# A two-layer kernel with routed experts: weighted rows written by choice and token, and another order of the first loads

## The diff under test

- The routed rows have four more values behind their 256 features: the token's number, the weight of its first choice, the difference between the weights of the second and the first, and the first choice's expert. Rows of the padding carry numbers of spare rows.
- In each block VectorE works out from them where each result row goes (`row_targets`: token number, plus 4,096 for the second choice) and weighs the rows as it takes them from PSUM. GpSimd writes them with two indirect DMAs per block to a table in order of choice and token, in place of the store in block order by SyncE.
- The next targets are worked out when the rows of the block two before have been written (`s_added`), as they share a slot.
- The split of the third weight moves from GpSimd to VectorE.
- At the end SyncE reads the two tables in order, and VectorE adds, gates and adds the residual, four tiles at a time.
- At the start, the first sequence and the first scale and shift are loaded ahead of the other weights, and the scale and shift of the first sequence come from a matmul of their own, straight to all partitions; the other rows go by DRAM as before. The small tables' loads move from ScalarE's queue to GpSimd's. The norm is written over the sequence itself.

The diff, cut:

```diff
+            mod_src = [w.rearrange("(c p) n -> p c n", p=P) for w in (wmod0, wmod1)]
+            for l, c in enumerate((c0, c1)):
+                sp.dma_start(c_rows[:, l, :], c).then_inc(s_loadc, 16)
+            sp.dma_start(stage_mod[0][:, :, 0:2 * E], mod_src[0][:, :, 0:2 * E]).then_inc(s_load_first, 16)
+            for g in range(G):
+                sp.dma_start(X[:, g * TG:(g + 1) * TG, :],
+                             x_dram[0, :, g * TG:(g + 1) * TG, :]).then_inc(s_x, 16)
             for i, (w, _, _) in enumerate(square_weights):
-                sp.dma_start(stage_sq[i], w.rearrange("(o p) i -> p o i", p=P)).then_inc(s_load, 16)
+                sp.dma_start(stage_sq[i], w.rearrange("(o p) i -> p o i", p=P)
+                             ).then_inc(s_load_qkv if i < 3 else s_load, 16)
+                if i == 2:
+                    sp.dma_start(stage_mod[0][:, :, 2 * E:NMOD], mod_src[0][:, :, 2 * E:NMOD]).then_inc(s_loadm, 16)
+                    sp.dma_start(stage_mod[1], mod_src[1]).then_inc(s_loadm, 16)
...
                 if t < BLANKS:
-                    sp.dma_start(routed_dram[t * P:(t + 1) * P, :], blank).then_inc(s_blank, 16)
+                    sp.dma_start(routed_dram[t * P:(t + 1) * P, :], blank[:, t % 2, :]).then_inc(s_blank, 16)
...
-                sp.wait_ge(s_h0, 2 * (b + 1))
+                sp.wait_ge(s_hT0_ps, (b + 1) * G * C)
...
                 row = sp.value_load(table[0:1, 1, bass.ds(k, 1)], min_val=0, max_val=ROWS - BLK)
                 if wait:
                     sp.wait_ge(s_xt, k - 1)
+                    sp.wait_ge(s_meta, k - 1)
...
-            sp.wait_ge(s_wt_sb, len(wt_banks))
-            for g in range(G):
-                load_batch(0, g)
-            for b in range(B + 1):
+            for b in range(1, B + 1):
...
+            sp.wait_ge(s_added, 32 * NBK)
+            for n in range(NG):
+                for k, rows in enumerate((Y1, Y2)):
+                    first = k * B * S + n * GT
+                    sp.dma_start(rows[n // G][:, n % G * TG:(n % G + 1) * TG, :],
+                                 results_dram[first:first + GT, :].rearrange("(t p) e -> p t e", p=P)
+                                 ).then_inc(s_results[n], 16)
...
+            pool.dma_start(bq_col[:, :], bq0.rearrange("(c p) -> p c", p=P), allow_slow_non_contiguous=True).then_inc(s_table, 16)
+            pool.dma_start(bk_col[:, :], bk0.rearrange("(c p) -> p c", p=P), allow_slow_non_contiguous=True).then_inc(s_table, 16)
+            for dst, src in ((bv_row[:, :], bv0), (bo0_row[:, :], bo0), (bo1_row[:, :], bo1), (scale_row[:, :], scale1),
+                             (bqkvu_row[:, 0:E], bq1), (bqkvu_row[:, E:2 * E], bk1),
+                             (bqkvu_row[:, 2 * E:3 * E], bv1), (bqkvu_row[:, 3 * E:4 * E], bu1)):
+                pool.dma_start(dst, src.partition_broadcast(P)).then_inc(s_table, 16)
+            pool.dma_start(convb_row[:, :], conv_b.partition_broadcast(P)).then_inc(s_table, 16)
+            for i in range(H0):
+                rows = slice(D0 * (i % 8), D0 * (i % 8) + D0)
+                pool.dma_start(filt[rows, i // 8, :, :],
+                             conv_w[:, i, :].partition_broadcast(D0)).then_inc(s_table, 16)
...
-            def out_weights_lo(k, s):
-
-                pool.wait_ge(s_w3_hi, k + 1)
-                nc.gpsimd.tensor_tensor(W3_lo[s], W3s[s], W3_hi[s].bitcast(F32), ALU.subtract).then_inc(s_w3_lo, 1)
-
-            def block_split(k, s):
-
-                out_weights_lo(k + 1, 1 - s)
-                weights_lo(k + 2, s, 0)
-                weights_lo(k + 2, s, 1)
+            def send_rows(k, s, after):
+
+                pool.wait_ge(s_yo, k + 1)
+                tick(2)
+                if after:
+                    pool.wait_ge(s_added, 32 * k)
+                    tick(4)
+                nc.gpsimd.drain()
+                for t in range(2):
+                    nc.gpsimd.indirect_dma_start(results_dram[:, :], bass.IndirectOffsetOnAxis(to_row[:, s, t:t + 1], 0),
+                                                 yrow[s][:, t, :], None).then_inc(s_added, 16)
+
+            def block_split(k, s, send, after):
+
+                if send:
+                    send_rows(k - 1, 1 - s, after)
+                for i in range(2):
+                    weights_lo(k + 2, s, i)
 
             for s in range(2):
                 for i in range(2):
                     weights_lo(s, s, i)
-                if s == 0:
-                    out_weights_lo(0, 0)
-            with pool.Fori(0, (NBK - 3) // 2) as pair:
+            block_split(0, 0, False, False)
+            block_split(1, 1, True, False)
+            with pool.Fori(1, (NBK - 3) // 2) as pair:
                 for s in range(2):
-                    block_split(pair * 2 + s, s)
-            block_split(NBK - 3, 0)
-            out_weights_lo(NBK - 1, 0)
-
-            for s in range(2):
-                pool.wait_ge(s_ys[s], 16 * ((NBK + 1 - s) // 2))
-            for n in range(B * T):
-                if n >= RING:
-                    pool.wait_ge(s_fin, n - RING + 1)
-                for k in range(TOP):
-                    at_k = (n // T * TOP + k) * T + n % T
-                    nc.gpsimd.indirect_dma_start(Yg[:, TOP * (n % RING) + k, :], None, expert_dram[:, :],
-                                                 bass.IndirectOffsetOnAxis(
-                                                     place_u[:, at_k:at_k + 1], 0)
-                                                 ).then_inc(s_yg[n % RING], 16)
+                    block_split(pair * 2 + s, s, True, True)
+            block_split(NBK - 3, 0, True, True)
+            for k in range(NBK - 3, NBK):
+                send_rows(k, k % 2, True)
...
+            pe.wait_ge(s_silu_wide, 1)
+            pe.wait_ge(s_load_first, 16)
+            for c in range(C):
+                last = mm(wide[0], silu_wide[:, c, :], stage_mod[0][:, c, 0:2 * E], start=(c == 0), stop=(c == C - 1))
+            last.then_inc(s_first_ps, 1)
+
+            def transpose_weights(banks):
+
+                for i in banks:
+                    if i >= 4:
+                        pe.wait_ge(s_wt_sb, i - 3)
+                    for k, blk in enumerate(wt_banks[i][0]):
+                        last = nc.tensor.transpose(bank[i % 4][:, k * P:(k + 1) * P], blk, ident[:, :])
+                    last.then_inc(s_wt_ps, 1)
+
+            pe.wait_ge(s_load_qkv, 48)
+            transpose_weights(range(3))
+            pe.wait_ge(s_loadm, 32)
             pe.wait_ge(s_silu_sb, 1)
...
-            for i, (blocks, _) in enumerate(wt_banks):
-                if i >= 4:
-                    pe.wait_ge(s_wt_sb, i - 3)
-                for k, blk in enumerate(blocks):
-                    last = nc.tensor.transpose(bank[i % 4][:, k * P:(k + 1) * P], blk, ident[:, :])
-                last.then_inc(s_wt_ps, 1)
+            transpose_weights(range(3, len(wt_banks)))
+            pe.wait_ge(s_wt_sb, len(wt_banks))
...
+            act.wait_ge(s_loadc, 32)
             nc.scalar.activation(silu_rows, c_rows, ACT.Silu).then_inc(s_silu_c, 1)
+            nc.scalar.preload_act_table_set("natural_log_exp_and_others")
             act.wait_ge(s_silu_ps, 1)
             copy(siluT[:, :, :, :].rearrange("p l c b -> p (l c b)"), wide[0][:, 0:2 * C * B]).then_inc(s_silu_sb, 1)
+            act.wait_ge(s_silu_sb, 1)
+            copy(silu_wide[:, :, :], siluT[:, 0, :, 0:1].to_broadcast([P, C, P])).then_inc(s_silu_wide, 1)
+            act.wait_ge(s_first_ps, 1)
+            copy(MODA[:, 0, 0, :], wide[0][:, 0:E]).then_inc(s_first_shift, 1)
...
-                dve.wait_ge(s_moda, 16 * (B + 1))
...
+                dve.wait_ge(s_first_shift, 1)
+                V_.tensor_scalar(MODA[:, 0, 1, :], wide[0][:, E:2 * E], 1.0, None, ALU.add)
...
+                for g in range(G):
+                    meta, tiles = routed[(b * G + g) % 4], slice(g * TG, (g + 1) * TG)
+                    V_.tensor_scalar(meta[:, :, E + 3:E + 4], top[:, 4, tiles].unsqueeze(2), -1.0, float(NX), ALU.mult, ALU.add)
+                    V_.tensor_scalar(meta[:, :, E:E + 1], own_row[:, tiles].unsqueeze(2), float(b * S), None, ALU.add)
...
+                for g in range(G):
+                    meta, tiles = routed[(b * G + g) % 4], slice(g * TG, (g + 1) * TG)
+                    first_w = weights[:, tiles].unsqueeze(2)
+                    V_.tensor_scalar(meta[:, :, E + 1:E + 2], first_w, 1.0, None, ALU.mult)
+                    V_.tensor_tensor(meta[:, :, E + 2:E + 3], weights[:, T + g * TG:T + (g + 1) * TG].unsqueeze(2),
+                                     first_w, ALU.subtract)
...
+            def row_targets(k, s, added):
+
+                if added:
+                    dve.wait_ge(s_added, 32 * k - 32)
+                row = [xrow[s][:, :, E + i:E + i + 1].rearrange("p t i -> p (t i)") for i in range(4)]
```

(247 more changed lines are left out.)

29 lines of the change are left out of this document (removed).

## What the kernel has to compute

```python
mod = (_silu(L0_c) @ L0_wmod).reshape(L0_c.shape[0], 6, 1, -1)
sa, ca, ga, sb, cb, gb = (mod[:, 0], mod[:, 1], mod[:, 2], mod[:, 3], mod[:, 4], mod[:, 5])
...
h = _layernorm(x, axis=-1) * (1 + ca) + sa
x = x + ga * _L0_attn_ref(h, ...)
...
def _L1_ffn_ref(x, Wg, W1, W2, W3):
    xf = x.reshape(-1, C)
    logits = xf @ Wg
    top_w, top_i = jax.lax.top_k(logits, TOP_K)
    top_w = jax.nn.softmax(top_w, axis=-1)
    one_hot = jax.nn.one_hot(top_i, E, dtype=xf.dtype)
    combine = jnp.einsum('nk,nke->ne', top_w, one_hot)
    h = jnp.einsum('nc,ech->enh', xf, W1)
    g = jnp.einsum('nc,ech->enh', xf, W2)
    y = jnp.einsum('enh,ehc->enc', jax.nn.silu(h) * g, W3)
    out = jnp.einsum('enc,ne->nc', y, combine)
    return out.reshape(B, T, C)
...
x = x + gb * _L1_ffn_ref(h, L1_ffn_Wg, L1_ffn_W1, L1_ffn_W2, L1_ffn_W3)
```

## The kernel as it stood

| | |
|---|---|
| time, median of 3 (lowest to highest) | 3,257.0 us (3,254.87 to 3,260.57) |
| the profiled execution | 3,252.35 us |
| its span in the profile | 3,250.6 us |
| PE (matmul) busy | 2,836.3 us, 87% |
| VectorE (DVE) busy | 2,272.7 us, 70% |
| ScalarE (ACT) busy | 1,990.6 us, 61% |
| GpSimd (POOL) busy | 1,983.7 us, 61% |
| DMA traffic | 455.87 MB, mean 140 GB/s |

### Profiler output for the unedited kernel

How to read it: one execution, slowest core, us unless ns; L and a number is a source line. 1 busy time by engine, 2 the same in 40 slices (tenths; PEclk the granted TensorE clock), 3 DMA queues, 4 the chain that set the end, 5 groups by cost and what they waited for, 6 DMA issues and landing times.

```text
span 3250.6 us, 59913 instructions
## 1 busy us (share of the span) xinstructions
PE 2836.3 (87%) x20532; PEld 2202.9 (68%) x20532; DVE 2272.7 (70%) x4087; ACT 1990.6 (61%) x2643; POOL 1983.7 (61%) x1340
## 2 busy tenths in 40 slices
PE   2999998999998999998999996888898985599980
PEld 1777776777775777776777774555565654599980
DVE  2688787787887787887887884576776675355544
ACT  2788785787875887875887873344333333366651
POOL 0699893799891998991998980111121203677766
PEclk8999999999999999999999998999999997799995
DMA  4699999799997998985998995001010001777754
GB/s 137 127 196 197 185 195 181 143 198 185 193 200 149 175 176 148 158 157 106 160 157 150 157 156 143 7 20 39 20 42 24 33 7 39 246 232 231 231 161 147
DMA packets 1219682, 455.87 MB, mean 140 GB/s; under 512 B 1081520, under 2 KB 1192888, under 8 KB 1219392
## 3 DMA queue, kind: packets, MB, share of 16 engines
q1 hardware_dynamic: 1206448, 431.12, 64.2%
q0 software_dynamic: 6752, 19.94, 1.8%
q10 hardware_dynamic: 6192, 1.11, 0.2%
HBM read 114.63 MB, written 68.99 MB: 56 GB/s over the span
## 4 chain that ended last, share of the span: by engine, by line
POOLq 34%; PE 26%; issue 15%; POOL 14%; DVE 4%; ACT 3%; DMA 1%; DVEq 1%; SPq 1%; ACTq 0%
POOLq L627 18%; POOLq L622 11%; POOL split L633 5%; POOL work L621 5%; POOLq L640 3%; PE pv_bank L904 3%; PE score_c L916 3%; PE pv_bank L961 2%; PE score_c L978 2%; POOL work L726 1%; PE pv_bank L1057 1%; PE score_b L1057 1%; PE score_b L1058 1%; PE pv_bank L1059 1%; PE score_b L1059 1%
## 5 line engine op out<-in xcount | busy, mean ns | idle before, releaser
L808 PE MATMUL score_a<-split 128*128 128x512 f32 x2064 | 527.8, 406 | 36.8 <-issue 13.8
L808 PE MATMUL score_b<-split 128*128 128x512 f32 x2064 | 514.5, 398 | 20.0 <-POOL split L633 12.7
L621 POOL TENSOR_SCALAR work<-work,filt_h 128x1024 f32<-128x1024 f32 x180 | 512.4, 2847 | 10.2 <-issue 10.2
L808 PE MATMUL score_c<-split 128*128 128x512 f32 x2016 | 503.0, 399 | 17.4 <-POOL split L633 13.4
L808 PEld LDWEIGHTS score_a<-split 128*128 128x128 f32 x2064 | 383.2, 192 | 117.2 <-issue 37.4
L675 POOL TENSOR_TENSOR work<-work,bqkvu_row 128x1024 f32<-128x1024 f32 x32 | 77.5, 2420 | 594.1 <-ACT work L1154 594.1
L808 PEld LDWEIGHTS score_b<-split 128*128 128x128 f32 x2064 | 375.2, 188 | 94.9 <-issue 14.7
L808 PEld LDWEIGHTS score_c<-split 128*128 128x128 f32 x2016 | 366.3, 188 | 89.8 <-issue 15.4
L823 PEld LDWEIGHTS pv_bank<-V_head,arena 128*128 128x128 f16 x4096 | 227.1, 96 | 135.5 <-issue 130.3
L623 POOL TENSOR_TENSOR hT<-hT,work 128x1024 f32<-128x1024 f32 x128 | 306.2, 2392 | 14.1
L823 PE MATMUL pv_bank<-V_head,arena 128*128 128x49 bf16 x4096 | 281.5, 186 | 2.9 <-DMA arena<-work 2.8
(11 more groups left out here) (299 smaller groups left out, 6613.0 us busy)
## 6 DMA issues: line engine op xcount, KB each, us to landing
work<-in_L_ffn_W_dram SPq DMA_DIRECT2D x117, 512.0 KB, 4.6
routed_rows_scratch<-KV SPq DMA_DIRECT2D x288, 128.0 KB, 2.7
work<-routed_rows_scratch SPq DMA_DIRECT2D x39, 256.0 KB, 4.1
expert_rows_scratch<-work SPq DMA_DIRECT2D x39, 256.0 KB, 4.1
arena<-work SPq DMA_TRANSPOSE x512, 4.4
X<-in_L_attn_query_dram SPq DMA_DIRECT2D x10, 512.0 KB, 6.7
heads_scratch<-work SPq DMA_DIRECT2D x4, 1024.0 KB, 5.5
arena<-heads_scratch SPq DMA_DIRECT2D x8, 512.0 KB, 4.1
```

The costliest lines, as they stand in the source:

```text
L621: nc.gpsimd.tensor_scalar(tap, K_raw[:, c, t:t + S], filt_h[i][:, c, t:t + 1], None, ALU.mult)
L808: last = mm(scores[lt % 3][:, ks], w[:, c, q], k[i][:, c, ks], start=(c == 0 and w is Q_hi and k is Kt_hi), stop=(c == C - 1 and w is Q_lo))
```

## On the chip

New time over old: 1.0142, so slower.

The changed kernel takes 3,305.5 us (median of 4 runs, 3,300.9 to 3,307.5) against 3,258.8 us before: a ratio of 1.0142, 95% interval 1.0125 to 1.016. It is 1.4% slower. The forecast was 3,208 us, which is faster.

The account below looks back on a forecast made before the run. The prediction took PE to bound the expert blocks at 9.05 us each. From 3,257 us it took 42 for the end and 22 for the start, and added 15 for the ring: 3,208 us, between 3,172 and 3,240.

Parts of the forecast that it names:

- The end: After the last blocks: the gathers go, leaving last writes, 8.4 MB read and 4.2 MB written; 50 us for 92, 42 less.
- The start: Loading and normalising the first sequence: the norm moves under weight loads and transposes, removing most PE idle; 22 us less.
- VectorE and GpSimd have room: In the expert blocks: the split moved to VectorE, the targets and two indirect DMAs on GpSimd fit into 9.05 us.
- The ring: In the blocks: rows kept, written, landed, next targets, next rows kept; 8.5 to 10.2 us, 15 us put down in all.
- GpSimd's own part: GpSimd's share of each block's cycle of rows kept, written, landed and next targets: estimated at 2.9 us.
- The way to be slower: In 39 blocks: writes landing in 6 us or more make about 11 us each, 76 us more, 3,269 us; slower: chance 0.06.

## Looking back

### Why the prediction was wrong

The main cause: in each block a VectorE comparison of two values per partition, with its operands in SBUF, waits until two weight splits on GpSimd have ended. It takes 2.7 us on the mean (median 2.9) for work of 0.2 us, and it lies on a ring of waits that then takes 12.3 us a block, where PE needs 9.05 and set the pace before. With its result and one other small tile put into PSUM, and nothing else changed, the kernel took 3,204.5 us in place of 3,305.5.

- **The end: right in its mechanism, and a little low.** The forecast was 50 us in place of 92 from the last blocks to the end: about 6 us for the last writes to land, and 12.6 MB at about 320 GB/s. Counted from the landing of the last result row, the trace gives 38.6 us in place of 89.3, 50.7 less. Between 3,270 and 3,290 us the DMA engines moved 381 GB/s, and from 3,270.8 us on VectorE bound the stretch, with three operations of 1.22 us for each of eight groups.
- **The start: right in its mechanism, and in its size by luck.** The forecast was 22 us less, from about 20 us in which PE stood idle. The first transposes of the normalised sequence begin at 44.8 us in place of 78.8, 34.0 us earlier, and the last routed row lands 21.9 us earlier. Of the 12.1 us taken back on the way, 6.9 are gone by the end of the first attention, whose last matmul of the scores into `score_a` begins at 1,934.2 us in place of 1,961.3, 27.1 us earlier. What took them back stays open.
- **VectorE and GpSimd have room: right, and of no use.** Neither is full in the blocks (72% and 63%). The third split costs VectorE 1.27 us, as estimated at 1.3.
- **The ring: seen, and mis-sized; this is the step that failed.** The forecast added up 3.2 us on VectorE, 2.9 on GpSimd and 2.4 to 4.1 for the landing of the written rows, 8.5 to 10.2 us a block, and put 15 us down for it. The blocks took 126 us more. The sum has no term for a wait for GpSimd's splits. How long the comparison takes does not depend on its size but on what GpSimd is doing, and GpSimd begins its splits, 4.74 us, right after the second write. In the block whose comparison starts at 2,968.84 us, the ring is 4.5 us from the rows taken out of PSUM to the end of the second write's issue on GpSimd, 4.8 us for the splits, and 2.9 us for the rest of the targets and up to the next rows taken out: 12.2 us. The landing runs beside the splits and is not on it.
- **GpSimd's own part was low.** It was put at 2.9 us, and took 4.5 us: 1.4 us until the first write starts, writes of 1.84 and 0.96 us, and 0.3 us between them.
- **The way to be slower was named, with the wrong cause.** It asked for landings of 6 us or more, and then for 11 us a block and 3,269 us; by the forecast's own terms 6 us would make 3.2 + 2.9 + 6 = 12.1 us a block. The landings took 2.4 to 4.6 us, 3.4 us on the median, so a block of that length came about in another way. With four slots for the targets in place of two, which takes the landing out of the wait before the comparison, the time was 3,297.5 us, 8 us less. With four slots and the two small tiles in PSUM it was 3,189.8 us, 2.1% under the kernel before, and 18 us under the forecast of 3,208; the blocks then took 389.8 us in place of 503.7, and 377.6 before the change.

The Trainium skill, page SBUF — State Buffer, section "Who interferes with whom", states a rule for this: a VectorE instruction that runs from SBUF to SBUF in a two-port mode shares a port pair with GpSimd, and so does one with two SBUF inputs beside a GpSimd instruction that reads SBUF, and whichever comes second waits for the whole instruction of the first; one with at most one SBUF input and outside those modes does not. The traces agree: the comparison took 2,682 ns as a tensor-scalar operation within SBUF, 2,595 ns as a tensor-tensor operation with two SBUF inputs, and 221 ns as the tensor-scalar operation with its output in PSUM, beside the same splits. That the tensor-scalar form ran in a two-port mode is not shown by any run here. In one point the traces go further: the wait lasted over two GpSimd instructions, not one.

### What to carry to other kernels

Before a small VectorE operation is put on a chain between blocks, look at what GpSimd does at that moment: with operands in SBUF, a comparison of two values took up to 4.22 us here (with four slots), beside 4.74 us of splits on GpSimd. With its result in a PSUM bank that lay free, it took 0.22 us. Only operations with one tensor from SBUF were tried in this way. When a ring of waits between engines is added up, each member has to be taken at the length that it has beside the others, and a long neighbour that starts just before a member belongs in the sum.

### What the hardware showed that was not expected

- The wait covered both splits of GpSimd, not only the one that was running: the comparison that starts at 2,968.84 us waits past the end of the first split, about 2,969.7 us (one split takes 2.4 us), to the end of the second at 2,972.02 us.
- It goes the other way too, it seems: the first indirect write of a block takes 1.84 us where the second takes 0.96, and it starts at 2,964.14 us, while VectorE subtracts two SBUF operands (2,963.91 to 2,965.13 us). In the trace of the changed kernel all 36 writes that begin during this subtraction take 1.83 to 1.86 us, and the other 42 take 0.96 to 0.99 us. So about 0.9 us of GpSimd's 4.5 in the ring goes along with the third split, which the change moved to VectorE. With four slots and the two small tiles in PSUM, a first write that began at 3,004.12 us, before that subtraction began at 3,004.43, took 0.99 us, and one that began 0.13 us behind it took 1.94 us. No run here tests this by itself.
- VectorE operations with one operand in PSUM ran beside GpSimd's splits at their usual length, 0.42 to 0.43 us for 256 values.
